# Attention with a fourth score bank and one transpose bank instead of two

**Profiler page.** How to read it: one execution, slowest core, us unless ns; L and a number is a source line. 1 busy time by engine, 2 the same in 40 slices (tenths; PEclk the granted TensorE clock), 3 DMA queues, 4 the chain that set the end, 5 groups by cost and what they waited for, 6 DMA issues and landing times.

```text
span 4434.4 us, 49915 instructions; the slowest of 8 cores (4393.6 to 4434.4 us)
## 1 busy us (share of the span) xinstructions
PE 3929.1 (89%) x19199; PEld 1860.7 (42%) x19553; DVE 954.3 (22%) x1709; ACT 958.1 (22%) x1555; POOL 88.3 (2%) x129
## 2 busy tenths in 40 slices
PE   2878787878768289999999999999999999999999
PEld 2344444444433144444444444444444444444444
DVE  5121212121211221221221221121122122122122
ACT  3465656465630310000000000000000000000000
POOL 0000000000000000000000000000000000000000
PEclk9778787878779599999999999999999999999999
DMA  6211111101046207247246246256255255265261
GB/s 198 69 20 24 20 24 20 29 17 28 15 59 94 39 1 114 44 71 114 38 76 113 36 80 106 36 86 101 37 92 95 37 97 90 37 102 85 37 107 76
DMA packets 74100, 284.41 MB, mean 64 GB/s; under 512 B 2960, under 2 KB 11408, under 8 KB 69776
## 3 DMA queue, kind: packets, MB, share of 16 engines
q0 software_dynamic: 68832, 247.61, 34.5%
q1 hardware_dynamic: 5040, 33.58, 2.2%
HBM read 520.39 MB, written 8.39 MB: 119 GB/s over the span
## 4 chain that ended last, share of the span: by engine, by line
PE 64%; DVE 1%; issue 1%; ACT 1%; DMA 1%; POOL 0%; DVEq 0%; ACTq 0%; POOLq 0%
PE psD L707 21%; PE psG L679 21%; PE psU L679 21%; DMA ebr_sb<-ebr 1%; DVE g_sb L694 1%; ACT lnb L649 0%; PE psL L654 0%; ACT L637 0%; DVE X2T L659 0%; DVE bnr L626 0%; DVE bnr L632 0%; DVE bnr L630 0%; DVE bnr L628 0%; ACT st_ln L637 0%; ACT st_ln L640 0%
## 5 line engine op out<-in xcount | busy, mean ns | idle before, releaser
L707 PE MATMUL psD<-wd_b,g_sb 128*128 128x512 bf16 x4264 | 939.9, 379 | 40.6 <-DVE g_sb L694 36.0
L679 PE MATMUL psG<-X2T,wg_b 128*128 128x512 bf16 x4266 | 942.3, 380 | 4.7 <-issue 0.2
L679 PE MATMUL psU<-X2T,wu_b 128*128 128x512 bf16 x4264 | 939.9, 379 | 4.6
L690 ACT ACTIVATE g_sb<-psG,cst 128x512 bf16<-128x512 f32 x272 | 187.0, 687 | 2611.8 <-PE psG L679 2611.8
L707 PEld LDWEIGHTS psD<-wd_b,g_sb 128*128 128x128 bf16 x4352 | 423.3, 98 | 557.3 <-issue 51.6
L679 PEld LDWEIGHTS psG<-X2T,wg_b 128*128 128x128 bf16 x4352 | 426.4, 98 | 515.0 <-issue 3.3
L679 PEld LDWEIGHTS psU<-X2T,wu_b 128*128 128x128 bf16 x4352 | 425.7, 98 | 513.6
L694 DVE TENSOR_TENSOR g_sb<-psU,g_sb 128x512 bf16<-128x512 f32 x272 | 188.2, 692 | 1682.7 <-PE psU L679 1682.7
L721 DVE SCALAR_TENSOR_TENSOR x_res<-psD,c_all,x_res 128x512 f32<-128x512 f32 x512 | 384.5, 751 | 540.3 <-PE psD L707 540.3
L368 PE MATMUL psS<-kt,qt 128*128 128x512 bf16 (+1 forms) x289 | 141.7, 530 | 129.8 <-ACT psb L391 93.3
L347 PE MATMUL psP<-ln1T,wvb 128*128 128x512 bf16 x1006 | 231.5, 390 | 1.1
(11 more groups left out here) (95 smaller groups left out, 1252.8 us busy)
## 6 DMA issues: line engine op xcount, KB each, us to landing
wg_b<-wgt POOLq DMA_DIRECT2D x16, 4096.0 KB, 29.3
wu_b<-wut POOLq DMA_DIRECT2D x16, 4096.0 KB, 29.4
wd_b<-wdt POOLq DMA_DIRECT2D x32, 2048.0 KB, 22.9
xsl<-xkv SPq DMA_DIRECT2D x16, 1024.0 KB, 5.4
wqb<-wq POOLq DMA_DIRECT2D x16, 512.0 KB, 5.1
wkb<-wk POOLq DMA_DIRECT2D x16, 512.0 KB, 5.1
wvb<-wv POOLq DMA_DIRECT2D x16, 512.0 KB, 5.1
x_res<-xkv SPq DMA_DIRECT2D x8, 1024.0 KB, 18.8
```

The lines of the kernel that those rows point to most:

```text
L679: e.matmul(p[:], w[:, ct, mi * 128:(mi + 1) * 128], X2T[:, ct, th * 512:(th + 1) * 512], start=(ct == 0), stop=(ct == NCT - 1))
L690: S.op("act", lambda e, p=p, mi=mi: e.activation(g_sb[:, mi, :], p[:], AF.Silu, bias=cst[:, 1:2], scale=1.0), reads=[ptok, ("cst",)], writ ...
L707: e.matmul(p[:], g_sb[:, ic, mtl * 128:(mtl + 1) * 128], wd_b[:, ic, co * 512:(co + 1) * 512], start=(ic == 0), stop=(ic == 7))
```

**Timings so far.**

| what | value |
|---|---|
| profiled execution, device time | 4435.98 us |
| its span on the slowest core (core 2) | 4434.4 us |
| spans of the 8 cores | 4393.6 to 4434.4 us |
| two executions without profile | 4510.49 and 5141.19 us |
| busy over the span: TensorE matmul, VectorE, ScalarE | 89%, 22%, 22% |
| busy from 500 to 700 us (attention): TensorE, VectorE, ScalarE | 157.99, 43.55, 121.48 us of 200 |
| granted TensorE clock there | 0.80 |

**Reference program.**

```python
def attn(x, Wq, bq, Wk, bk, Wv, bv, Wo, bo):
    q = einsum('btc,hcd->bhtd', x, Wq) + bq
    k = einsum('btc,hcd->bhtd', x, Wk) + bk
    v = einsum('btc,hcd->bhtd', x, Wv) + bv
    scores = einsum('bhtd,bhsd->bhts', q, k) * D ** -0.5
    probs = softmax(scores + causal, axis=-1)
    y = einsum('bhts,bhsd->bhtd', probs, v)
    return y.transpose(0, 2, 1, 3).reshape(Bn, Tn, H * D) @ Wo + bo

x = x + attn(layernorm(x), ...)     # x: 4 x 2048 x 2048
x = x + moe(layernorm(x), ...)
```

**Modification.** The score buffer `psS` goes from three PSUM banks to four, and its chunks rotate over four. The two transpose buffers `psPT` become one, under one token, so that a round of transposes waits until the copy of the round before is done. PSUM is 8 banks in either version: two for projections, four or three for scores, one or two for transposes, one for the product with the values.

```diff
-                    psS = EA(nc.psum_tensor("psS", [128, 1536], F32))
-                    psPT = [EA(nc.psum_tensor(f"psPT{j}", [128, 1024], BF16)) for j in range(2)]
+                    psS = EA(nc.psum_tensor("psS", [128, 2048], F32))
+                    psPT = [EA(nc.psum_tensor("psPT0", [128, 1024], BF16))] * 2
...
-                            bk = rb[0] % 3
+                            bk = rb[0] % 4
...  (pt_part)
-                            pttok = ("psPT", ri % 2)
+                            pttok = ("psPT", 0)
...  (vtrans)
-                            pttok = ("psPT", ri % 2)
+                            pttok = ("psPT", 0)
```

**Outcome.** The edit cost 3.5% of the run time.

The changed kernel is slower: the ratio of its times to those of the kernel before is 1.0347, with a 95% interval of 1.0315 to 1.0379. That is about 153 us.

The account below looks back on a forecast made before the run. ScalarE was taken to set attention's softmax phase, so a fourth score bank gives about nothing. Delays of 6.9 and 3.8 us make 10.7 us a head, 170 us over 16 heads, from 4436 to about 4605 us, range 4530 to 4700.

Parts of the forecast that it names:

- 170 us were forecast: Attention, whole kernel: loss from the single transpose bank, 10.7 us a head over 16 heads.
- The 6.9 us before the projections: Steps with blocks 4 and 5: the next head's projections start late, 4.4 us, or 6.9 us with the first delay.
- the late exponentials of the last block: Step with block 4: second round, value product and next scores queue behind the first copy; next exponentials 2.5 us later.
- the wait for the last copy: Next step: projections must wait for ScalarE's late copy, the second round and a value product, about 4.4 us.
- The 3.8 us at the end of a head: Head's end: four copies and two value copies, back to back before, each alternate with their transposes, 3.8 us more.
- 16 heads at 10.7 us: Attention: the delays before the projections and at the head's end, summed per head, 170 us in all.
- a fourth score bank is worth about nothing because ScalarE is full: Softmax phase: the bank lets TensorE run further ahead of an already full ScalarE, so about nothing gained.
- the strongest way to the other side: Score matmuls' 93.3 us of waiting is on the path, transposes hide: about 4345 us; faster by over 2% given 0.03.

**Why the prediction was right in its direction and cause, and where it went wrong.**

**Right: what makes the kernel slower.** The prediction said that with one transpose bank the second round of a block's transposes must wait for the copy of the first, and that ScalarE takes its work in order, so that the copy comes late. That is the main cause, and it is the whole loss: with one transpose bank and the three score banks of the kernel before, the kernel took 4575 to 4578 us, the same as the full change (4575 to 4581 us), against 4415 to 4442 us before. In the changed kernel the transposes stand idle for 348.4 us, 309.1 of them until a copy ends (84.4 and 68.3 us before).

The Trainium skill, page "PSUM — Partial Sum Buffer", section "Summary: rules for kernel authors", says that while an engine reads a PSUM bank, TensorE should be given a different one. The trace agrees: without the other bank the copies and transposes at the end of a head alternate, 6.57 us for four rounds instead of 4.12.

**Right: where.** The prediction put most of the loss before the next head's projections (6.9 us a head) and the rest at the end of the head (3.8 us). The projections start 32.74 us after a head's first exponential, 26.57 us before: 6.2 us. From the first transposes of block 6, the last but one of a head, to the next head's first exponential it takes 13.70 us (9.01 before): 4.7 us. With the single bank for blocks 4 and 5 alone, whose transposes come before the next projections, the kernel was 103 us slower; with it for blocks 6, 7 and the values alone, at the end of the head, 54 us; together 157 us.

**Wrong: the size. 170 us were forecast, 153 measured by the ratio** (160 between the most common executions, 4418 and 4578 us). Three terms of the sum were off, and its base.

- The 6.9 us before the projections were 6.2 in one head and 6.1 in the mean over core 5. The first part, the late exponentials of the last block, was 2.0 us rather than 2.5 (24.82 us after the head's first exponential instead of 22.79), and the second part, the wait for the last copy, 4.1 rather than 4.4.
- The 3.8 us at the end of a head were 4.7 in one head of core 1 and 4.2 in the mean over the 15 changes of head on core 5 (13.14 us instead of 8.96). Taking turns alone costs less than was forecast: where the granted clock stayed at 1.00, in 6 of the 15, the stretch took 12.2 us, which is 3.2 more. In the other 9 it took 13.35 to 14.19 us at 0.76 to 0.87. In the head of core 1 the clock was 0.78, and the 16 matmuls of its last value product took 1.80 us instead of 1.05. The forecast left the clock out, so that it came near the mean here is luck. The Trainium skill, page "TensorE: Matmul & The Clock Gate", section "A second HAM failure mode: psum-queue depth-cycling", says that short idle times between groups that cycle through PSUM make the clock go up and down. The trace agrees only in part: between the rounds TensorE idles 0.5 to 1.5 us, but with three score banks and one transpose bank the same rounds took 12.2 to 12.3 us at 1.00 at all 15 changes of head on core 5, and on core 1 of that execution at 7 of them. What decides it stays open.
- The sum took 16 heads at 10.7 us. Between the first and the last exponential lie 15 changes of head, and 154.7 us over 15 is 10.3 us each, with the last head's own delay in it.

**Wrong: the base, by about 18 us, the largest single error.** The prediction added its sum to 4436 us, the profiled execution. That one was a little long: its slowest core had a span of 4434.4 us at a clock of 0.928, the other die's cores 4393.6 to 4409.5 us at 0.934 to 0.936. Most of the executions compared took 4413 to 4420 us. The forecast of 4605 us was 27 us above the 4578 measured: about 18 from the base and about 10 from the sum.

**Wrong: that a fourth score bank is worth about nothing because ScalarE is full.** In the changed kernel it is worth nothing, as forecast, but not for the reason given; that this term came out right is luck. With four score banks and both transpose banks (a projection bank sharing a score bank) the kernel took 4383.6 us, 31 us less than the 4414.3 us of the kernel before. ScalarE's work did not move: the exponentials' idle time was 29.5 us, against 30.2. What moved is TensorE. In the kernel before, the last score chunk of a head waits for an exponential (3.13 us in one head of core 5), and the transposes of block 5, a value product and then the next head's projections stand behind it; with the fourth bank the projections start 24.16 us after the first exponential instead of 26.57. The step that failed is the reading of a full ScalarE as the one limit: the projections, about 36 us of TensorE time in a 72 us head, come when ScalarE's stretch ends, so a head ends sooner when TensorE gets to them sooner. The prediction named as the strongest way to the other side that the 93.3 us which the score matmuls waited for exponentials lie on the path after all; the gain is about a third of that. Most of the waiting only moved: with the fourth score bank and both transpose banks the idle time before the score matmuls fell from 126.0 to 5.4 us on core 5, that before the transposes rose from 84.7 to 194.9 us. In the changed kernel that gain can't appear, since the same transposes then wait for a later copy: the score matmuls idle 0.0 us, the transposes 348.4 us, and the projections start 32.6 to 32.7 us after the head's first exponential with three score banks or four.

**What to carry to other kernels.**

A PSUM bank is worth what stands behind the wait that it removes, not the wait itself: ask at which place of the reader's order the copy comes that frees the bank, and what the writer's order holds behind it. Here TensorE stood 5 us a time for a copy of 1.00 us, because four exponentials and a normalisation come before it on ScalarE, and the next head's projections stood behind that wait. And when no bank is left, look for two buffers that are never in use together before taking one from a pair: a projection bank over a score bank gave the fourth score bank and 31 us, where taking it from the transposes cost 153.

**What the runs showed that was not expected.**

- A wait can be removed altogether and the time not move: the score matmuls' idle time went from 129.8 us to 0.0 in the changed kernel, yet with three score banks and one transpose bank, where it was 79.0 us (core 1), the kernel took the same time.
- TensorE's granted clock in the same work differed between kernels whose waits lie in other places. The first 32 projection matmuls of a head took 8.52 us at a granted clock of 0.84 in the kernel before, 9.23 us at 0.77 with the single bank for blocks 4 and 5, and 7.68 us at 0.94 with the single bank for blocks 6, 7 and the values. Over the 16 heads of core 5 they took 136.3, 144.9 and 124.9 us, some 10 us more or less than before.
- The granted clock can be low in different places at the same total time. On core 5 of the changed kernel these matmuls took 134.8 us, with a lower clock at the end of 9 heads; with three score banks and one transpose bank they took 148.4 us, with 1.00 at the end of every head. The time of the two kernels is the same.
